# Attention with 128-row score tails and a reordered turn, in a one-core transformer tower

**Profiler page.** The page is one execution under the profiler, slowest core; times in us unless marked ns, Lnnn a source line. Parts: engine busy times, 40 slices in busy tenths (PEclk is TensorE's granted clock), DMA queues, the critical chain, the costliest instruction groups (busy, mean ns, idle before and its releaser), DMA issues. The chain is left out here.

```text
span 924.2 us, 16183 instructions
## 1 busy us (share of the span) xinstructions
PE 821.8 (89%) x5880; PEld 730.5 (79%) x5880; DVE 530.5 (57%) x1404; ACT 479.5 (52%) x1282; POOL 265.2 (29%) x477
## 2 busy tenths in 40 slices
PE   0599999999999999986688888779989999999998
PEld 0498989898989898975467666658878898898887
DVE  4764545545444545246577767326877556666565
ACT  2255353535353544441376868545645665566654
POOL 5462020202020202021157777700206016051070
PEclk9899999999999999999677999799999999999999
DMA  8443333333241415051201110030000000000000
GB/s 240 111 86 70 78 70 78 70 72 76 64 83 56 92 47 100 36 108 25 70 1 61 62 61 25 37 91 1 1 1 1 1 18 1 1 18 1 18 1 18
DMA packets 33615, 47.30 MB, mean 51 GB/s; under 512 B 4672, under 2 KB 28608, under 8 KB 33536
## 3 DMA queue, kind: packets, MB, share of 16 engines
q1 hardware_dynamic: 28240, 34.63, 16.3%
q0 software_dynamic: 2544, 9.05, 3.3%
q10 hardware_dynamic: 2752, 2.59, 1.2%
HBM read 30.53 MB, written 15.73 MB: 50 GB/s over the span
## 5 line engine op out<-in xcount | busy, mean ns | idle before, releaser
L1518 DVE TENSOR_TENSOR ffn_hid_lo<-ffn_gelu,ffn_hid_hi 128x512 fp32r<-128x512 f32 x120 | 95.6, 799 | 108.6 <-ACT ffn_hid_hi L1492 107.3
L1446 PE MATMUL ffn_ps_out<-ffn_weights_w,ffn_hid_hi 128*128 128x384 f32 x480 | 144.9, 358 | 3.4 <-DVE ffn_hid_lo L1518 3.1
L1488 ACT ACTIVATE ffn_gelu<-ffn_ring,ffn_b 128x512 f32<-128x512 f32 x120 | 82.3, 686 | 113.9 <-PE ffn_ring L1435 111.1
L450 POOL TENSOR_SCALAR attn_probs<-attn_probs,attn_inverse 128x128 f32<-128x128 f32 x128 | 48.1, 375 | 298.2 <-DVE attn_inverse L738 290.4
L1447 PE MATMUL ffn_ps_out<-ffn_weights_w,ffn_hid_lo 128*128 128x192 f32 x480 | 121.0, 252 | 0.0
L1446 PEld LDWEIGHTS ffn_ps_out<-ffn_weights_w,ffn_hid_hi 128*128 128x128 f32 x480 | 90.7, 189 | 10.3 <-DVE ffn_hid_lo L1518 5.3
L1447 PEld LDWEIGHTS ffn_ps_out<-ffn_weights_w,ffn_hid_lo 128*128 128x128 f32 x480 | 91.7, 191 | 4.2
L931 POOL TENSOR_SCALAR mix_probs<-mix_probs,mix_inverse 128x128 f32<-128x128 f32 x192 | 75.3, 414 | 57.5 <-DVE mix_inverse L1182 57.4
L607 ACT ACTIVATE attn_probs<-ps_scores,attn_neg_max 128x128 f32<-128x128 f32 x128 | 45.3, 366 | 78.6 <-DVE attn_neg_max L734 78.6
L1492 ACT ACTIVATE ffn_hid_hi<-ffn_gelu 128x512 fp32r<-128x512 f32 x120 | 75.9, 632 | 3.8
L1376 POOL TENSOR_SCALAR ffn_bias_part<-ffn_b,ffn_gates 128x192 f32<-128x192 f32 x64 | 37.4, 602 | 136.6 <-DVE ffn_gates L1552 135.4
(11 more groups left out here) (270 smaller groups left out, 2216.6 us busy)
## 6 DMA issues: line engine op xcount, KB each, us to landing
v_rows<-attn_v_flat SPq DMA_DIRECT2D x16, 768.0 KB, 3.3
attn_v_rows<-v_rows SPq DMA_DIRECT2D x128, 96.0 KB, 3.7
mix_stage<-in_w POOLq DMA_DIRECT2D x5, 576.0 KB, 5.6
mix_stage<-in_w POOLq DMA_DIRECT2D x10, 192.0 KB, 3.2
mix_stage<-in_w POOLq DMA_DIRECT2D x5, 384.0 KB, 4.2
attn_stage_main<-in_w_qkv SPq DMA_DIRECT2D x2, 768.0 KB, 8.2
h_rows<-hin SPq DMA_DIRECT2D x8, 192.0 KB, 2.7
ffn_base<-h_rows SPq DMA_DIRECT2D x1, 1536.0 KB, 9.2
```

The costliest lines, as they stand in the source:

```text
L450: last = nc.gpsimd.tensor_scalar(probs[:, n, j, :], probs[:, n, j, :], inverse[:, n, j:j + 1], float(D) ** -0.5, ALU.mult, ALU.mult)
L1446: nc.tensor.matmul(ps_out[:, b, 0:2 * D], hid_hi[:, i % 3, tile], w2[:, c, :, :], start=c == 0, stop=False)
L1488: nc.scalar.activation(gelu[:, i % 2, :], ring[:, bank("L1", i), :], ACT.Gelu, bias=b1[:, f * HC + c:f * HC + c + 1]).then_inc(chunk_read, 1)
L1518: nc.vector.tensor_tensor(hid_lo[:, i % 3, :], gelu[:, i % 2, :], raw(hid_hi[:, i % 3, :]), ALU.subtract).then_inc(lo_ready, 1)
```

**Old kernel.**

- median of 3 runs: 922.94 us (922.38 to 923.53)
- the profiled execution: time, span: 925.93 us, 924.2 us
- TensorE matmul busy: 821.8 us (89%)
- TensorE weight load busy: 730.5 us (79%)
- VectorE busy: 530.5 us (57%)
- ScalarE busy: 479.5 us (52%)
- GpSimd busy: 265.2 us (29%)

**Computes.**

```python
def _L0_attn_ref(x, W_qkv, b_qkv, W_proj, b_proj):   # x: (16, 128, 192), 8 heads of 192
    b, n, c = x.shape
    qkv = x @ W_qkv + b_qkv
    q, k, v = jnp.split(qkv, 3, axis=-1)
    q = q.reshape(b, HEADS, n, HIDDEN)                # a plain reshape: (128, 1536) -> (8, 128, 192)
    k = k.reshape(b, HEADS, n, HIDDEN)
    v = v.reshape(b, HEADS, n, HIDDEN)
    energy = jnp.einsum('bhqd,bhkd->bhqk', q, k)
    attn = jax.nn.softmax(energy, axis=-1) / jnp.float32(HIDDEN ** 0.5)
    out = jnp.einsum('bhal,bhlv->bhav', attn, v).reshape(b, n, HEADS * HIDDEN)
    return out @ W_proj + b_proj

h = _L0_tok_ref(x, mask, ...)                         # embedding, layer norm
h = h + _L0_attn_ref(_layernorm(h), ...)              # the stage that changes
h = h + _L0_ffn_ref(_layernorm(h), ...)
```

**Patch.** The tails `q_tail` and `k_tail` get 128 rows; GpSimd clears rows 64 to 127 of both once, between the low halves of the V and of the K weights, and the matmul of the tails contracts all 128 rows. What is written to the tails is still rows 0 to 63. The list of a turn has the same steps in another order: T0 and T1 come before the first Q step and T2 and T3 before Q6, V5 comes before S2, all of O0 to O3 stand together ahead of M2, V0 to V2 stand together ahead of O0, and the Q steps run in stretches of six to nine, broken only by VectorE's B steps and by V.

```diff
--- before.py
+++ after.py
@@ -222,7 +222,7 @@
         xt_hi, xt_lo, xt_twin_hi, xt_twin_lo = (sb(n, [P, UT], F32R) for n in ("xt_hi", "xt_lo", "xt_twin_hi", "xt_twin_lo"))
 
         q_main, k_main = (sb(n, [P, UG, P]) for n in ("q_main", "k_main"))
-        q_tail, k_tail = (sb(n, [TAIL, UG, P]) for n in ("q_tail", "k_tail"))
+        q_tail, k_tail = (sb(n, [P, UG, P]) for n in ("q_tail", "k_tail"))
         probs = sb("probs", [P, QUADS, QUAD, P])
         pt = sb("pt", [P, 2, QUAD, P])
         v_flat = sb("v_flat", [P, QKV])
@@ -254,9 +254,10 @@
         SLOTS_OF = {"V": 1, "T": 1, "X": 2, "Q": 1}
         HIS_OF = {"X": 2}
         WAY_IN = " ".join(f"A{i}" for i in range(EMBED_PARTS)) + " N0 N1 N2 N3 N4 N5 X0 W0 V0 V1 V2 Q0 Q1 " + " ".join(f"A{EMBED_PARTS + i} Q{2 + 2 * i} Q{3 + 2 * i}" for i in range(EMBED_PARTS)) + " Q20 Q21 Q22 Q23"
-        TURN = """S0 +N0 +N1 S1 +N2 I0 V3 +N3 +N4 V4 +N5 I1 S2 V5 +X0 S3 T0 +Q0 I2 I3 +Q1 T1 +Q2 M0 R0 -Z0 +Q3 +Q4 +Q5 M1 R1
-                  -Z1 -Z2 +Q6 +B0 +Q7 T2 +Q8 +B1 +Q9 O0 +Q10 O1 T3 -Z3 -Z4 +Q11 +B2 O2 M2 R2 -Z5 -Z6 -Z7 +V0 O3 +Q12 F0 -Z8 -Z9 +Q13 M3 R3
-                  -Z10 -Z11 -Z12 -Z13 -Z14 +V1 +Q14 +B3 +Q15 +V2 +Q16 +B4 O4 +Q17 +B5 +Q18 O5 +Q19 +B6 +Q20 +Q21 +B7 +Q22 +Q23 +B8 O6 O7 -Z15 F1"""
+
+        TURN = """S0 +N0 +N1 S1 +N2 I0 V3 +N3 +N4 +N5 V4 I1 V5 T0 S2 +X0 S3 T1 I2 M0 R0 +Q0 I3 +Q1 -Z0 +Q2 +Q3 -Z1 +Q4 +Q5 -Z2 M1 R1 T2 T3 -Z3
+                  +B0 +Q6 +Q7 +B1 +Q8 +Q9 -Z4 +B2 +Q10 +Q11 +V0 +V1 -Z5 +V2 O0 -Z6 O1 -Z7 O2 O3 F0 M2 R2 -Z8 -Z9 +Q12 +B3 +Q13 +Q14 +B4 +Q15 +Q16
+                  +B5 +Q17 -Z10 M3 R3 -Z11 +Q18 +B6 +Q19 +Q20 +B7 +Q21 +Q22 +B8 +Q23 -Z12 -Z13 O4 -Z14 O5 O6 O7 -Z15 F1"""
         plan = lambda steps, more=True, first=(0, 0): plan_of(steps, SLOTS_OF, HIS_OF, {"M": "T", "V": "X", "Q": "X"}, more, first)
         SLOTS_BEFORE = 2 + QK_SLOTS + VCUTS
         HIS_BEFORE = 2
@@ -320,7 +321,7 @@
         pool_main = [sem(f"pool_main{i}") for i in range(3)]
         setup_step = Signal(sem("setup_step"), 0)
         emb_step = Signal(sem("emb_step"), 0)
-        biases_loaded = sem("biases_loaded")
+        biases_loaded, tails_padded = sem("biases_loaded"), sem("tails_padded")
         mix_raw, mix_half = sb("mix_raw", [P, 2, 3 * D]), sb("mix_half", [P, 3 * D], F32R)
         mix_loaded, mix_hi_ready = sem("mix_loaded"), sem("mix_hi_ready")
         dve_step = Signal(sem("dve_step"), NORM_STEPS, NORM_STEPS)
@@ -428,6 +429,9 @@
             nc.gpsimd.affine_select(out=keep["ident"][:, :], in_=keep["ident"][:, :], compare_op=ALU.not_equal,
                                     fill=1.0, base=0, pattern=[[-1, P]], channel_multiplier=1).then_inc(ident_ready, 1)
             weight_lows(W_V)
+            for tail in (q_tail, k_tail):
+                nc.gpsimd.memset(tail[TAIL:P, :, :], 0.0).then_inc(tails_padded, 1)
+            pool.wait_ge(tails_padded, 2)
             weight_lows(W_K)
             for unit in range(2, UNITS):
                 gather(unit)
@@ -502,6 +506,8 @@
             def scores(turn, n, slot, hi, source):
                 if n == 0:
                     wait_emptied(pe, turn, -1)
+                    if turn == 0:
+                        pe.wait_ge(tails_padded, 2)
                 if n < UNIT:
                     pe.wait_ge(out_read.sem, out_read.at(turn, n - UNIT))
                 pe.wait_ge(exps_ready.sem, exps_ready.at(turn, n - 2))
@@ -597,7 +603,7 @@
                 if main is not None:
                     last = nc.scalar.activation(spread(k_main if is_k else q_main, main), from_ring(slot), ACT.Identity, bias=bias)
                 else:
-                    last = nc.scalar.activation(spread(k_tail if is_k else q_tail, pair), from_ring(slot, 0), ACT.Identity, bias=bias[0:TAIL, :])
+                    last = nc.scalar.activation(spread((k_tail if is_k else q_tail)[0:TAIL], pair), from_ring(slot, 0), ACT.Identity, bias=bias[0:TAIL, :])
                 last.then_inc(emptied["act"].sem, 1)
 
             def exps(turn, n, slot, hi, source):
@@ -714,7 +720,7 @@
                 if main is not None:
                     return
                 dve.wait_ge(ring_filled.sem, ring_filled.at(turn, slot))
-                nc.vector.tensor_scalar(spread(k_tail if is_k else q_tail, pair + 1), from_ring(slot, 1), bias[TAIL:P, :], None,
+                nc.vector.tensor_scalar(spread((k_tail if is_k else q_tail)[0:TAIL], pair + 1), from_ring(slot, 1), bias[TAIL:P, :], None,
                                         ALU.add).then_inc(emptied["dve"].sem, 1)
 
             def biased_v(turn, i, slot, hi, source):
```

**Forecast.** TensorE was taken to bound the attention stage. The 128-row tails at -10 us, the order at +4, an about even last turn and some chance of shorter waits made -7 us: 915.5 us, range 909 to 922.

**Outcome.** The kernel now needs 1.3% less time.

The change makes the kernel faster: 910.22 us (median of 5 runs, 905.92 to 912.25) against 922.89 us (5 runs, 922.38 to 923.53). The ratio is 0.9868, with a 95% interval of 0.9839 to 0.9897. That is 12.7 us less.

The account below looks back on a forecast made before the run.

Parts of the forecast that it names:

- 0.7 us in each of seven turns: Attention turns: net loss from the new order of steps, waits that come less the wait that goes, near 4 us.
- the order costs 4 us net: Order of steps in a turn: new waits outweigh the one removed, net loss near 4 us over seven turns.
- The wait that goes: TensorE's wait for the copy of the first turned quad: 0.60 us a turn, the new order's only gain.
- The waits that come: First turning waits some 0.5 us for GpSimd's quad; fourth and fifth projection wait some 0.8 us for slots.
- The last turn was called even: Last attention turn: the new order was said to leave its time about even.
- the 128-row tails give 10 us: Attention scores: avoiding changes between 128 and 64 rows saves 6 to 12 us over 32 quads, taken as 10.
- whatever shortens TensorE's stream counts in full: Attention stage: TensorE bounds it, busy 44.40 of 45.00 us, so a shorter stream counts in each of eight turns.
- the clears were put at nothing: Start of the kernel: the two clears fall in GpSimd's idle time before the K weights.

**Why the prediction was right, and which of its steps failed.**

**The outcome.** Forecast were 915.5 us, with a range of 909 to 922, and faster. The kernel went from 922.9 to 910.2 us. Direction and range held, but the sum behind them was wrong in both terms, and that they held is partly luck: the forecast charged the order with 4 us, and it gave 9.0; it credited the 128-row tails with 10 us, and they gave nothing alone and some 3 to 4 on top of the order. The two errors cancel in part. (The order's 4 was itself too low by its own working: 0.7 us in each of seven turns is 4.9.)

**The main cause is the order, and over half of it is one wait.** With the order alone the kernel took 914.6 us, 9.0 us less than before, and with the 128-row tails alone 923.4 us, the same as before (ratio 0.9997). The old order made a projection, and TensorE with it, wait in every turn until ScalarE had copied the first turned quad (four groups of probabilities, transposed by TensorE) out of its slot in the ring of four PSUM banks that the turnings and the projections share. The new one puts two quads of scores between that turning and the first projection, and the copy is done in that time. The steady turn fell from 47.57 to 46.71 us, which in six steady turns is 5.2 of the 9.0 us. The last turn gave 1.8, and some 2 us in the profiles lie behind the attention, where the code is the same.

**Failed: "the order costs 4 us net".** It saved 9.0. Three things were off in it:
- The wait that goes was priced at the 0.60 us that the profile lists. It cost 0.85 us: a turning and a projection that take 1.04 us took 1.89.
- The waits that come were put at 0.5 us for GpSimd's first quad and 0.8 us for ring slots. With 64-row tails there is hardly any: some 0.1 us at the first turning, none at the slots. With 128-row tails they are real, 0.66 us between starts (0.50 listed) and 0.34 us. They belong to the pair of changes, and the prediction charged them to the order.
- The last turn was called even. It fell from 38.7 to 36.9 us by the order alone, and to 35.4 with both.

Taken for the pair, every term of the steady turn erred to the same side: the shorter scores were put at 1.25 us a turn (10 us over eight turns) and shortened the stream by 1.5, the wait that goes at 0.60 and it was 0.85, the waits that come at 1.3 and they were 1.0.

**Failed: "the 128-row tails give 10 us".** The mechanism was right: each change between 128 and 64 rows cost 0.19 us (with mains and tails issued in turn there are 24 more of them a turn, and it took 4.63 us longer; with 128-row tails the same alternation cost nothing). A pair of quads went from 4.24 to 3.49 us, so TensorE's stream of a turn is 1.5 us shorter. What failed is the sentence that whatever shortens TensorE's stream counts in full. TensorE was busy for 44.40 of 45 us, but early in a turn the chains through VectorE, ScalarE and GpSimd arrived together with it. In the old order 1.2 of the 1.5 us came back as waits for the normalised input, its low halves and the first copy; the turn fell by 0.30 us. In the new order some 1.0 us came back (0.66 in starts at the first turning, 0.34 at the projections) and the turn fell by 0.50 us, from 46.71 to 46.21. With three quarters of GpSimd's scaling left out, the wait for it went, and the turn fell to 45.68 us, the kernel to 905.8 us.

**Failed: the clears were put at nothing.** They do fall in GpSimd's idle time, as the prediction says, but one of them delays VectorE: a two-element operation beside the second clear took 1.74 us instead of 0.17, and the first scores started at 61.0 instead of 59.6 us. With the tails alone this took back most of what the steady turns gave (6 x 0.30 = 1.8 us). Moving the clears to a later place brought the scores forward to 59.7 us and no time, because the first turning then waited longer for GpSimd.

**Whether both together give more than the parts.** The medians say 12.7 us against 9.0 and 0.1, but the excess of 3.6 us stands against intervals of 2 to 3 us on each ratio, so it is not clear of noise. In six steady turns it is 8.2 us against 5.2 and 1.8, which repeats from turn to turn: the new order leaves TensorE other work while the same chains run, so it loses less of the shorter scores. The rest of the excess that the profiles show is mostly clock. The last turn took 40.9 us with the tails alone, and the busy rows by windows of before, of the tails alone, and of the tails with mains and tails issued in turn (the column ahead of the last two is the granted clock) show that only the second ran it at a lower clock:

```profile
410.00:420.00 10.00, 7.87 (x77) 7.22 (x78) 5.97 (x31) 3.82 (x10) 2.28 (x7) 1.00 0.56 81
```

```profile
410.00:420.00 10.00, 9.05 (x70) 8.36 (x69) 6.14 (x32) 2.39 (x4) 0.74 (x2) 0.66 0.51 74
```

```profile
410.00:420.00 10.00, 8.94 (x98) 8.14 (x98) 6.33 (x33) 2.66 (x5) 1.34 (x4) 1.00 0.52 80
```

A mean of 0.66 there is a mix of the 2.4 and the 1.2 GHz level. The third kernel has the same order of steps as the second, the same steady turn (47.27 us) and the same waits ahead of the two products with V (1.98 and 0.95 us), kept 1.00, and took 37.4 us for its last turn: so the 3.5 us more of the second go with its clock. Why one run lost it and the other not stays open. Turn 0 of the order alone was slowed in the same way, by some 1.7 us (an estimate: it was 2.2 us longer than with both, where the steady turn was 0.5 longer). At an equal clock the profiles up to the mixer would give some 7.8 us for the order and 1.8 for the tails, against 11.1 for both (estimates by subtraction).

**What stays open besides.** Of 20.0 us between the two profiled spans 8.9 lie behind the attention, in code that the change doesn't touch. That stretch lasted 489.4 us in before, 487.1 and 485.6 with one half of the change, and 480.5 with both. With both and the clears moved, so with the same turns, it lasted 486.5, which speaks for chance and against the change. TensorE's granted clock rises and falls there (0.50 to 1.00 in windows of 10 us, at other times in each kernel), and from 600 to 700 us only the profiled execution of after kept 1.00; these are before and after, and the other kernels whose traces bear on this had 0.95 or 0.96:

```profile
600.00:700.00 100.00, 87.96 (x533) 75.68 (x532) 62.57 (x188) 51.74 (x80) 9.25 (x7) 0.95 0.08 22
```

```profile
600.00:700.00 100.00, 93.91 (x566) 82.16 (x566) 74.20 (x214) 56.86 (x88) 25.75 (x24) 1.00 0.00 1
```

No experiment tested whether the change has a part in it. Up to the mixer the profiles show 11.1 us less with both halves, 6.1 with the order alone, and 1.7 more with the tails alone.

**What to carry to other kernels.**

A busy share of 99% on the engine that bounds a stage says that the chains beside it are hidden, but not by how much. Before a saving on that engine is counted in full, look how late the other engines deliver at each hand-over; where they arrive with it, shorten the stream and reorder it in the same change: here a steady turn fell by 0.30 us with the first alone, by 0.86 with the second, and by 1.36 with both. Before two profiles of one execution each are compared stage by stage, look at the granted clock of each stage: here a lower clock went with 3.5 us more in one last turn. Where matmuls of 128 and 64 rows mix, count the changes of size and price them, and compare that with zero rows that are cleared once.

**What the runs showed of the hardware.**

- A change between 128 and 64 rows on TensorE costs 0.19 us at full clock, for float32 matmuls of 128 columns. An instruction with 128 rows takes no longer than one with 64: behind the first two of a group both start 0.11 us apart.
- A clear on GpSimd that reads nothing (64 x 2048 elements, 1.80 us) held up a VectorE TENSOR_SCALAR of two elements until it ended, 1.74 us instead of 0.17, in both places tried. The first clear, beside VectorE's two-source additions and statistics, held up none of them. In the run with one group scaled VectorE came to these small operations earlier, and three met work of GpSimd: 2.22 us beside the subtraction for the V weights, 1.82 and 1.73 beside the clears. This agrees with the Trainium skill (SBUF — State Buffer, "SBUF: two separate sides"): GpSimd and VectorE share a pair of ports as an exclusive lock, which VectorE needs for its two-port modes, and for two SBUF inputs only against a GpSimd operation that reads SBUF. Whether the small operation runs in such a mode no trace here shows.
- An idle time of 0.60 us listed on TensorE cost 0.85 us between starts, and waits of 0.1 to 0.25 us showed only in the starts. The distance of the starts is the measure.
- A mean granted clock of 0.66 over 10 us of the last turn went with 3.5 us more for that turn (40.9 against 37.4 us, with the same order of steps and the same waits before it).
